# One message-passing network on one core: edge passes without index copies, with a four-group ring for the running maximum, the relu on ScalarE, and a new order of VectorE's operations

**Trace summary.** One profiled execution on the slowest core, in us unless ns is written; L12 is line 12 of the kernel. 1 busy time (PEld: TensorE's weight loads), 2 busy tenths in 40 slices (PEclk: granted clock), 3 DMA queues, 4 the chain that ended last, 5 costly groups with the idle time before them and its releaser, 6 DMA issues. The chain is left out here.

```text
span 3740.4 us, 64268 instructions
## 1 busy us (share of the span) xinstructions
PE 2341.4 (63%) x14265; PEld 1908.3 (51%) x14265; DVE 2785.0 (74%) x4350; ACT 1624.6 (43%) x3227; POOL 2392.1 (64%) x2164
## 2 busy tenths in 40 slices
PE   2443336699999956665555464666666346666663
PEld 2333324566666633555555354666665346666653
DVE  4444444389999954699999646999999369999993
ACT  1111103255555533455555423555555135555551
POOL 6777751467777750577777517777775377777752
PEclk9999998689999978777777767999999679999996
DMA  7555550367878740476667507887776268788861
GB/s 240 127 128 127 126 111 12 115 188 225 226 214 225 218 121 1 135 200 194 195 198 200 154 28 198 207 208 210 208 206 182 61 186 209 209 206 209 209 173 42
DMA packets 668323, 620.13 MB, mean 166 GB/s; under 512 B 75730, under 2 KB 574994, under 8 KB 667738
## 3 DMA queue, kind: packets, MB, share of 16 engines
q1 hardware_dynamic: 312986, 225.80, 24.5%
q0 software_dynamic: 88336, 220.66, 21.5%
q10 hardware_dynamic: 266928, 172.84, 15.0%
HBM read 436.19 MB, written 183.01 MB: 166 GB/s over the span
## 5 line engine op out<-in xcount | busy, mean ns | idle before, releaser
L469 POOL DMA_INDIRECT rows_in<-e_table,idx x1568 | 1809.3, 1154 | 760.5 <-issue 516.9
L1008 ACT ACTIVATE clip<-xd 128x512 f32<-128x512 f32 x784 | 486.2, 620 | 209.9 <-DVE xd L906 208.3
L1031 ACT ACTIVATE rows_out<-PS 128x512 f32<-128x512 f32 x490 | 290.6, 593 | 626.3 <-PE PS L640 605.3
L925 DVE TENSOR_TENSOR_SCAN den<-rw,den,pw 128x512 f32<-128x512 f32 x388 | 496.5, 1280 | 3.2 <-PE PS L640 3.2
L600 PE MATMUL PS<-W,rows_in 128*128 128x128 f32 x784 | 241.8, 308 | 406.8 <-DVE one_hot L851 216.3
L925 DVE TENSOR_TENSOR_SCAN num<-rw,num,pv 128x512 f32<-128x512 f32 x388 | 489.1, 1261 | 0.0
L469 POOL DMA_INDIRECT rows_in<-in_x,idx x392 | 391.0, 997 | 132.5 <-issue 113.1
L640 PE MATMUL PS<-W,num 128*128 128x128 f32 x1960 | 372.9, 323 | 34.0 <-ACT rows_out L1031 16.3
L900 DVE TENSOR_TENSOR_SCAN U<-score,U,marks_b 128x512 f32<-128x512 f32 x291 | 371.9, 1278 | 0.0
L995 ACT ACTIVATE qx<-PS 128x512 f32<-128x512 f32 x196 | 117.7, 600 | 562.0 <-PE PS L601 547.4
L600 PEld LDWEIGHTS PS<-W,rows_in 128*128 128x128 f32 x784 | 120.7, 154 | 452.2 <-DVE one_hot L851 319.5
(11 more groups left out here) (244 smaller groups left out, 4749.0 us busy)
## 6 DMA issues: line engine op xcount, KB each, us to landing
marks_b<-marks_d SPq DMA_DIRECT2D x294, 256.0 KB
win<-e_window SPq DMA_DIRECT2D x1176, 64.0 KB
e_out<-rows_out ACTq DMA_DIRECT2D x196, 268.0 KB
e_out<-rows_out ACTq DMA_DIRECT2D x98, 512.0 KB
e_out<-rows_out ACTq DMA_DIRECT2D x98, 272.0 KB
e_out<-rows_out ACTq DMA_DIRECT2D x98, 256.0 KB, 2.6
rows_in<-e_table,idx POOLq DMA_INDIRECT x1568
A<-in_ea SPq DMA_DIRECT2D x98, 256.0 KB, 4.8
```

Of the source, the lines that this page charges most:

```text
L469: pool.indirect_dma_start(rows_in[:, x.r, j, 0:k], None, table_d[e], bass.IndirectOffsetOnAxis(ap=idx[:, x.r, j:j + 1], axis=0)).then_inc( ...
L925: nc.vector.tensor_tensor_scan(out[:, s, :], rw[:, s, :], x, init, ALU.mult, ALU.add).then_inc(SEM[e, n], 1)
L1008: nc.scalar.activation(clip[:, n, :], xd[:, s, :], ACT.Relu, scale=sign).then_inc(SEM[e, "clipped"], 1)
L1031: nc.scalar.activation(rows_out[:, s, :, 0:D], bank(b).rearrange("p (c d) -> p c d", d=D), ACT.Copy).then_inc(SEM[e, "evac"], 1)
```

**Starting point.**

- time, median of 3 runs: 3753.02 us (3750.42 to 3754.91)
- profiled execution, span: 3740.4 us
- VectorE (DVE) busy: 2785.0 us, 74%
- GpSimd (POOL) busy: 2392.1 us, 64%
- TensorE (PE) busy: 2341.4 us, 63%
- ScalarE (ACT) busy: 1624.6 us, 43%
- DMA traffic: 620.13 MB, mean 166 GB/s

**Task.**

```python
# layer 0
messages = segment_sum(nodes[src] @ W_msg.T + b_msg, dst)
...
# layer 1
alpha = einsum('ehc,ehc->eh', q[dst], k[src] + e) / sqrt(C)
ex = exp(alpha - segment_max(alpha, dst)[dst])
msg = (v[src] + e) * (ex / (segment_sum(ex, dst)[dst] + 1e-16))
...
# layer 2
m = relu(node_feats[src] + edge_feats) + 1e-7
ex = exp(m - segment_max(m, dst)[dst])
agg = segment_sum(m * ex / segment_sum(ex, dst)[dst], dst)
...
# layer 3, twice
e = leaky_relu(a_s[s] + a_d[d], 0.2)
p = exp(e - segment_max(e, d)[d])
out = segment_sum(h[s] * p / (segment_sum(p, d)[d] + 1e-16), d)
```

**Modification.**

- GpSimd reads the indices straight from the table of all indices, without copies, and its gathers are written out for all 98 groups instead of looped; the semaphore that it raised between two waits is gone.
- U becomes one line of four groups, so that the end of a group's maximum is the head of the next; one column is copied only at the wrap, once in four groups.
- The relu of e2 moves from VectorE to ScalarE; the 1e-7 that it added is put back where the aggregate is masked. TensorE expands e2's rows two groups ahead.
- VectorE's order: another operation (in e1 the product of queries and keys for the next group, else the weighted values pv of the group before) stands between a maximum and its difference.
- Some small weight tiles share the space of score and xd.

```diff
-        idx = sb("idx", [P, RING, CH], U32)
...
-        U = sb("U", [P, 2, GE + 1])
+        U = sb("U", [P, 1 + RING * GE])
+        U_IN = [U[:, 1 + r * GE:1 + (r + 1) * GE] for r in range(RING)]
+        U_EX = [U[:, r * GE:(r + 1) * GE] for r in range(RING)]
+        U_END = [U[:, (r + 1) * GE:(r + 1) * GE + 1] for r in range(RING)]
...
-        We_f = sb("We_f", [K_ATTR, 2 * D])
-        We_hi, We_mid, We_lo = (sb(f"We_{n}", [K_ATTR, 2 * D], BF16) for n in BIAS_PART)
+        We_f = score[0:K_ATTR, 0, 0:2 * D]
+        We_hi, We_mid, We_lo = (xd[0:K_ATTR, 0, n * D:(n + 1) * D].bitcast(BF16) for n in range(3))
...
-            def body(x):
-                g, s = x.g, x.s
-                if past(g, RING):
-                    pool.wait_ge(SEM[e, "expanded"], g - RING + 1)
-                pool.wait_ge(SEM[e, "idx_here"], g + 1)
-                pool.sem_inc(gate_pool, 1)
+            if e == "e0":
+                pool.wait_ge(loaded["src"], LOADS["src"])
+            for x in map(Group, range(GROUPS)):
+                if past(x.g, RING):
+                    pool.wait_ge(SEM[e, "expanded"], x.g - RING + 1)
                 for j in range(CH):
+                    c = x.g * CH + j
                     pool.indirect_dma_start(rows_in[:, x.r, j, 0:k], None, table_d[e], bass.IndirectOffsetOnAxis(
-                        ap=idx[:, x.r, j:j + 1], axis=0)).then_inc(SEM[e, "rows_here", x.r], 16)
-
-            stream(pool, body)
+                        ap=src[:, c:c + 1], axis=0)).then_inc(SEM[e, "rows_here", x.r], 16)
...
-                transposes(MAX_BANK, [U[:, s, 0:GE], score[:, s, :]]).then_inc(SEM[e, "max_turned"], 1)
...
                 sources(Group(0))
+                if kind == "soft":
+                    sources(Group(1))
...
-                if kind in ("sum", "soft") and more:
+                if kind == "sum" and more:
                     sources(x.by(1))
+                if kind == "soft" and below(g, GROUPS - 2):
+                    sources(x.by(2))
...
-            dve.wait_ge(loaded["src"], LOADS["src"])
-            for s in range(RING - 1):
-                nc.vector.tensor_copy(idx[:, s, :], src[:, s * CH:(s + 1) * CH]).then_inc(SEM["e0", "idx_here"], 1)
...
+            step("s.minus").tensor_scalar(minus_live[:, :], deg[:, :], 0.0, -1.0, ALU.is_gt, ALU.mult).then_inc(
+                whole_done, 1)
...
-            def copy_idx(x):
-                g, s, u = x.g, x.s, x.u
-                if past(g, RING):
-                    dve.wait_ge(SEM[e, "rows_here", x.r], 16 * CH * x.v)
-                nc.vector.tensor_copy(idx[:, x.r, :], src[:, bass.ds(g * CH, CH)]).then_inc(SEM[e, "idx_here"], 1)
...
-            def messages(x):
-
-                g, s = x.g, x.s
-                dve.wait_ge(SEM[e, "expanded"], g + 1)
-                if past(g, 2):
-                    dve.wait_ge(SEM[e, "x"], g - 1)
-                    dve.wait_ge(SEM[e, "pv"], g - 1)
-                nc.vector.tensor_scalar(score[:, s, :], bank(V_BANK + s), 0.0, 1e-7, ALU.max, ALU.add).then_inc(
-                    SEM[e, "scored"], 1)
...
-                if past(g, 2):
-                    if kind == "gat":
-                        dve.wait_ge(SEM[e, "max_turned"], g - 1)
-                if past(g, 1):
-                    nc.vector.tensor_copy(U[:, s, 0:1], U[:, 1 - s, GE:GE + 1]).then_inc(SEM[e, "u_head"], 1)
-                else:
-                    nc.vector.memset(U[:, s, 0:1], LOW).then_inc(SEM[e, "u_head"], 1)
-                init = U[:, 1 - s, GE:GE + 1] if past(g, 1) else LOW
-                nc.vector.tensor_tensor_scan(U[:, s, 1:GE + 1], a, flag_b[:, x.r, :], init, ALU.max,
-                                             ALU.add).then_inc(SEM[e, "u"], 1)
-                dve.wait_ge(SEM[e, "u_head"], g + 1)
+                if kind == "gat" and past(g, RING):
+                    dve.wait_ge(SEM[e, "max_turned"], g - RING + 1)
+                if x.r == 0:
+                    head = U[:, 0:1]
+                    if past(g, 1):
+                        nc.vector.tensor_copy(head, U_END[RING - 1]).then_inc(SEM[e, "u_head"], 1)
+                    else:
+                        nc.vector.memset(head, LOW).then_inc(SEM[e, "u_head"], 1)
+                init = U_END[(x.r - 1) % RING] if past(g, 1) else LOW
+                nc.vector.tensor_tensor_scan(U_IN[x.r], a, flag_b[:, x.r, :], init, ALU.max, ALU.add).then_inc(
+                    SEM[e, "u"], 1)
+
+            def differences(x):
+                g, s = x.g, x.s
+                a = bank(A_BANK) if kind == "attn" else score[:, s, :]
+                if x.r == 0:
+                    dve.wait_ge(SEM[e, "u_head"], x.v + 1)
                 dve.wait_ge(SEM[e, "u"], g + 1)
                 if past(g, 2):
                     dve.wait_ge(SEM[e, "clipped"], 2 * (g - 1))
-                nc.vector.tensor_tensor(xd[:, s, :], U[:, s, 0:GE], a, ALU.subtract).then_inc(SEM[e, "x"], 1)
-
-            def softmax_sums(x):
+                nc.vector.tensor_tensor(xd[:, s, :], U_EX[x.r], a, ALU.subtract).then_inc(SEM[e, "x"], 1)
+
+            def weighted(x):
                 g, s = x.g, x.s
                 dve.wait_ge(SEM[e, "weights"], 2 * g + 1)
                 dve.wait_ge(SEM[e, "scored" if kind == "soft" else "expanded"], g + 1)
@@ -913,6 +906,9 @@
                     dve.wait_ge(SEM[e, "num"], g)
                 value = score[:, s, :] if kind == "soft" else bank(V_BANK + s)
                 nc.vector.tensor_tensor(pv[:, :], value, pw[:, s, :], ALU.mult).then_inc(SEM[e, "pv"], 1)
...
+
+            def scans(x):
+                g, s = x.g, x.s
                 dve.wait_ge(SEM[e, "weights"], 2 * g + 2)
...
-            if kind != "sum":
-                for g in range(RING - 1):
-                    copy_idx(Group(g))
...
-                if below(g, GROUPS - RING + 1):
-                    copy_idx(x.by(RING - 1))
...
-                if kind == "soft":
-                    messages(x)
                 if kind == "gat":
                     leaky(x)
                 running_max(x)
                 if kind == "attn" and below(g, GROUPS - 1):
                     product(x.by(1))
+                elif past(g, 1):
+                    weighted(x.by(-1))
+                differences(x)
+                if kind == "attn" and below(g, GROUPS - 1) and past(g, 1):
+                    weighted(x.by(-1))
                 if past(g, 1):
-                    softmax_sums(x.by(-1))
+                    scans(x.by(-1))
...
-                softmax_sums(Group(GROUPS - 1))
+                weighted(Group(GROUPS - 1))
+                scans(Group(GROUPS - 1))
...
+            def messages(x):
+
+                g, s = x.g, x.s
+                act.wait_ge(SEM[e, "expanded"], g + 1)
+                if past(g, 2):
+                    act.wait_ge(SEM[e, "x"], g - 1)
+                    act.wait_ge(SEM[e, "pv"], g - 1)
+                nc.scalar.activation(score[:, s, :], bank(V_BANK + s), ACT.Relu).then_inc(SEM[e, "scored"], 1)
...
+                if kind == "soft" and below(g, GROUPS - 1):
+                    messages(x.by(1))
...
+            if kind == "soft":
+                messages(Group(0))
...
-                nc.vector.scalar_tensor_tensor(R[:, tiles, 0:D], R[:, tiles, 0:D], -1.0, live_rows(tiles, D),
-                                               ALU.mult, ALU.mult).then_inc(part_done[b], 1)
+                nc.vector.scalar_tensor_tensor(R[:, tiles, 0:D], R[:, tiles, 0:D], 1e-7,
+                                               live_rows(tiles, D, minus_live), ALU.subtract, ALU.mult).then_inc(
+                    part_done[b], 1)
```

More of the change, by code:

```diff
@@ L124 @@
         ("s.lo", 1), ("s.hi", 1), ("s.lof", 1), ("s.hif", 1), ("e0.edges", 0),
-        ("s.deg_out", 1), ("s.live", 1),
+        ("s.deg_out", 1), ("s.live", 1), ("s.minus", 1),
         ("s.within", 2), ("s.total", 2), ("s.total_out", 1), ("s.run", 1), ("s.end", 1), ("s.end2", 1), ("s.end3", 1),
@@ L226, in gnn @@
         live = sb("live", [P, TILES])
+        minus_live = sb("minus_live", [P, TILES])
         slot = sb("slot", [P, TILES], U32)
@@ L297, in gnn @@
         TABLES = len(PARTS) * 16
-        gate_pool = sem("gate_pool")
         gate_sp = sem("gate_sp")
@@ L312, in gnn @@
             kind = KINDS[e]["kind"]
-            for n in ["idx_here", "expanded", "num", "turned", "evac"] + USED[kind]:
+            for n in ["expanded", "num", "turned", "evac"] + USED[kind]:
                 SEM[e, n] = sem(f"{e}_{n}")
@@ L650, in turn_max @@
                     pe.wait_ge(SEM[e, "max_evac"], g)
-                transposes(MAX_BANK, [U[:, s, 0:GE], score[:, s, :]]).then_inc(SEM[e, "max_turned"], 1)
+                transposes(MAX_BANK, [U_EX[x.r], score[:, s, :]]).then_inc(SEM[e, "max_turned"], 1)
             if kind == "attn":
@@ L1218, in two, with live_rows @@
                     nc.vector.tensor_tensor(out[:, c], x[:, c], y[:, c], op).then_inc(part_done[b], 1)
-            def live_rows(tiles, n):
```

(3 more changed lines are left out.)

**Effect.** Run time went down by 3.1%.

The changed kernel takes 3631.97 us (median of 4 runs, 3626.63 to 3644.97) against 3751.72 us for the kernel before on the same chips: a ratio of 0.9691, 95% interval 0.967 to 0.9713, 120 us less.

| pass | before, us | after, us | difference |
|---|---|---|---|
| e0 (sum) | 499.4 | 495.1 | -4 |
| e1 (attention, 8 heads) | 614.0 | 587.1 | -27 |
| e2 (softmax per channel) | 576.0 | 559.1 | -17 |
| e3 (attention, 2 heads) | 611.7 | 574.4 | -37 |
| e4 (the same again) | 611.6 | 575.9 | -36 |

A forecast was written before the change was run, and what follows sets the result against it. VectorE was taken to bound the four softmax passes, GpSimd the first. 193 us off VectorE, less 50 for GpSimd's limit in the third pass, plus 25 in the first, gave 168 us net, about 3585; predicted 3580 us, 3480 to 3660.

The forecast's parts named there:

- VectorE's idle time between a maximum and its difference: Four softmax passes: the wait between maximum and difference goes, 54.8 us in three passes and 18 in the attention pass.
- VectorE as the limit of all four softmax passes: Four softmax passes: VectorE sets the pace, busy 532.5 of 570 us inside the third, with GpSimd close behind.
- Copies: VectorE: index copies and three quarters of the head copies go; half counted because they overlap neighbours, 28 + 22 us.
- The relu: Third pass: its move from VectorE to ScalarE saves 58 + 12 us, counted within VectorE's gain.
- The size of GpSimd's floor: Third pass: at 997 + 338 ns a gather GpSimd needs 5.3 us a group, losing about 50 us.
- GpSimd's loop: First pass: with the loop gone GpSimd may fall from 5.34 to about 5.1 us a group, 25 us.
- The way to slower: All five passes: straight-line gathers cost 1.55 us each, 6.2 us a group, about 3800 us; chance of slower 0.04.

The follow-up runs named there:

- e2: Not a run: the third edge pass of the kernel, softmax per channel; 576.0 us in the kernel before, 559.1 us in the changed kernel.
- e1: Not a run: the attention pass with 8 heads; 614.0 us in the kernel before, 587.1 us in the changed kernel.
- e0: Not a run: the first pass, a sum; 499.4 us in the kernel before, 495.1 us in the changed kernel.
- e3: Not a run: the attention pass with 2 heads; 611.7 us in the kernel before, 574.4 us in the changed kernel.
- e4: Not a run: the same attention pass with 2 heads again; 611.6 us in the kernel before, 575.9 us in the changed kernel.

**Why the prediction came out as it did.**

The prediction was 3580 us (3480 to 3660); the kernel takes 3632. The direction and the range held, and the gain of 168 us that it summed up is 120 us. The main cause of the measured outcome: in e3 and e4 VectorE set the pace and has less to do in each group, which gave 37 and 36 us; in e1 the gain ended after 27 us, where TensorE is busy without a pause (500.00 of 500 us); in e2 it ended after 17 us, where GpSimd's gathers took over as the limit, at 1130 + 305 ns each, 5.74 us a group; in e0 these gathers set the pace as before, and 4 us came.

By pass the prediction's terms add up to 25 us for e0, 51 for e2 (101 taken from VectorE, 50 given back to GpSimd) and about 31 for each of e1, e3 and e4. So e2 and e0 fell short by 34 and 21 us and e1 by 4, and e3 and e4 gave 12 more than counted. That the total stayed in the range is in part luck, since these misses have different signs.

- **VectorE's idle time between a maximum and its difference (73 us were counted, 18 in each of four passes).** The mechanism was right where VectorE sets the pace: this idle time fell from 54.8 to 0.3 us in three passes, and with the old order put back e3 and e4 each took 20 to 21 us longer. In e1 it earned nothing: with the old order back that pass took 587.3 us instead of 587.1, and TensorE was busy 500.00 of 500 us in both. In e2 it came as 13 us, through the gathers, which lengthened from 1130 to 1162 ns with the old order.
- **VectorE as the limit of all four softmax passes.** For e1 this step looked past TensorE, which was busy 493 of 500 us there before the change, VectorE 475. TensorE's 6.02 us a group left e1 some 0.3 us of its 6.33 to gain, about 30 us. What was counted there, 31 us, is near the 27 us that came, but not for the reason given.
- **Copies (50 us counted).** No run had them back alone. With the old order and no copies e3 took 595.8 us against 611.7 before, and e4 596.1 against 611.6, so about 16 us in each is left for the copies and whatever else changed there, against some 13 counted for each pass.
- **The relu (70 us counted on VectorE, 50 of them taken back for GpSimd).** This is the step that failed furthest. With the relu put back on VectorE alone the kernel takes 3606 us, so its move to ScalarE costs 26 us; VectorE is then busy 489 of 500 us in e2 and its gathers take 1079 ns. The 0.66 us a group that VectorE saved became waiting: 82.7 us of idle time ahead of its sums over the whole run of the changed kernel, behind TensorE, which waits for gathered rows. That GpSimd sets e2's pace was shown by taking a quarter of its gathers away, with the bytes kept: e2 fell from 559 to 465 us, 4.79 us a group, and VectorE was busy 416.5 of 420 us. (SyncE then moved as many bytes of other rows.) The 4.8 us a group that the prediction gave VectorE in e2 was right.
- **The size of GpSimd's floor.** The prediction took e0's gather, 997 + 338 ns, as the floor in e2: 5.3 us a group. In e2 it is 1130 + 305 ns, 5.74 us. A gather that starts while VectorE runs an operation with two tensor inputs in SBUF waits until that operation ends: 1173 of 1187 gathers that started in the maximum over scores in SBUF were stretched, and the mean of all 1187 was 698 ns over 950; 0 of 343 were stretched where the scores lay in PSUM. With the relu's result moved to PSUM and all else as it was, e2's mean gather fell from 1130 to 1063 ns and the kernel to 3600 us. So the length of a gather belongs to a pass's operations on VectorE; it can't be carried over from another pass. The rows before already had e2's own length, 1187 ns. At 5.97 us for four gathers it was as long as e2's group, which took 5.94 us (576.0 us for 97) and not the 5.8 that the prediction read from a window of 570 us that does not hold all 98 groups.
- **GpSimd's loop (25 us counted in e0).** The loop, its index wait and its gate cost next to nothing: a gather of e0 took 997 ns with 329 ns after it before, and 1000 with 320 after. The pass became 4 us shorter.
- **The way to slower.** Gathers written out did not become dearer than looped ones; this case did not occur. Its price was also too low: 6.2 us for 98 groups in five passes is 3038 us, 125 more than the passes took before, so about 3880 us and not 3800.

What stays open: why the stretches between and around the passes, which the change hardly touches, took 838 us in the profiled execution against 828 before; with single parts of the change edited they took 832 to 837.

**What to carry to other kernels.**

Before work is taken off a busy engine, look at the next engine with no waits of its own: here GpSimd's gathers in e2 had 305 ns gaps and no releaser, so 0.66 us less a group on VectorE was turned into waiting. That sign alone does not decide, since a gather's length contains the time for which VectorE holds it up: in e3 GpSimd had no waits either (1182 + 305 ns), and there VectorE, busy 559 of 570 us, set the pace. A gather issued by GpSimd costs 950 ns or up to 1.9 us here, depending on which VectorE operation it starts in; an operand in PSUM let it through (0 of 1332 stretched), while one tensor input in SBUF instead of two was not enough in the one-hot compare (572 of 573). Ask in each pass which engine sets the pace: the same move of the difference gave 20 us in e3, where VectorE did, and nothing in e1, where TensorE was busy 500 of 500 us.

**What was not expected of the hardware.**

- Gathers and VectorE's operations interlock: with the relu added to VectorE, e2's gathers got 52 ns shorter (1130 to 1078 ns in the mean) and the pass 17.5 us faster. VectorE's own operations are not seen to lengthen in turn: the maximum takes 1279 ns with scores in SBUF and 1281 with scores in PSUM.
- A gather that starts in the first 60 ns of such an operation is mostly let through (70 of 1488 over all six traces were stretched, the one-hot compare included): at 1758.28 us one started 0.01 us after a sum with two inputs in SBUF and took 0.95 us, at 1759.53 another started 0.08 us into the maximum and took 1.94 us.
- TensorE's granted clock during e0 was 1.00, its 2.4 GHz level, in the kernel before and 0.51, close to its 1.2 GHz level, in the changed kernel, and e0 was no longer for it (499.4 and 495.1 us): TensorE waits for gathered rows for 271 of 495 us there. With the relu put back, which leaves e0 as it is, the clock was 1.00 and e0 took 495.4 us.
